# Queries made with channels on partitions, and the token sum as a column, in a linear attention

### What does this kernel compute?

```python
x = x + L0_attn(layernorm(x)); x = x + L0_ffn(layernorm(x))
x = x + L1_attn(layernorm(x)); x = x + L1_ffn(layernorm(x))

def L1_attn(X, W_in, b_in, W_out, b_out):        # D = 256
    QKV = jnp.einsum('bsd,ed->bse', X, W_in) + b_in
    Q, K, V = jnp.split(QKV, 3, axis=-1)
    Q = rope(Q, D // 2)      # first 128 channels turned in pairs (0,1), (2,3), ...
    K = rope(K, D // 2)
    A = jnp.sum(K / jnp.maximum(norm(K), 1e-12) * V, axis=-2)   # over the tokens
    Y = A[:, None, :] * Q
    return jnp.einsum('bsd,ed->bse', Y, W_out) + b_out + X
```

### What does the change do?

The queries of a batch are made as channels x tokens: the weights are the stationary side, and the bias is added by ScalarE in the eviction, which comes in two halves. The channel order is changed so that the two channels of a rotated pair lie on one partition, in two halves of the buffer, and GpSimd rotates 64 partitions x 512 columns. The key-value product is formed without the inverse norms, and the token sum is a product of its 128x128 blocks with the column of inverse norms, so that A comes out as a column. ScalarE and VectorE multiply the queries by that column while they split them, so the product yb and its transposes are gone. A small table is loaded besides, and some semaphores are merged.

```diff
@@ -429,6 +431,9 @@
             return t[:, b * n:(b + 1) * n].rearrange("p (k t) -> p k t", k=TOPK)
 
 
+        def pairs(buf):
+            return buf[:, :].rearrange("p (c n) -> p c n", c=KD)
+
         def hidden(g):
             return (bP, bG)[g % 2]
 
...
@@ -752,10 +757,15 @@
                 pool.wait_ge(b_ssm, b + 1)
                 ops.tensor_tensor(krn[:, :], ssm[:, :], mhalf[:, :], ALU.pow).then_inc(b_krn, 1)
                 pool.wait_ge(b_qev, b + 1)
-                rot = v2(qb, NT)[:, :, 0:P].rearrange("p t (e j) -> p t e j", e=2)
-                t1, t2 = (u[:, :].rearrange("p (t e j) -> p t e j", t=NT, e=2) for u in (qt1, qt2))
-                cb = c1r[:, 0].rearrange("p t (o j) -> p t o j", o=1).broadcast_to([P, NT, 2, 64])
-                rotate(rot, t1, t2, rot, cb, c1r[:, 1], b_qrot, b + 1).then_inc(b_qr, 1)
+                half = P // 2
+                q, t1, t2 = (pairs(u)[0:half] for u in (qb, qt1, qt2))
+                cos, sin = (cs1t[0:half, i * S:(i + 1) * S] for i in range(2))
+                ops.tensor_tensor(t1, q, cos.rearrange("p (o n) -> p o n", o=1).broadcast_to([half, KD, S]), ALU.mult)
+                ops.tensor_tensor(t2[:, 0], q[:, 1], sin, ALU.mult)
+                ops.tensor_tensor(t2[:, 1], q[:, 0], sin, ALU.mult).then_inc(b_qrot, 1)
+                pool.wait_ge(b_qrot, b + 1)
+                ops.tensor_tensor(q[:, 0], t1[:, 0], t2[:, 0], ALU.subtract)
+                ops.tensor_tensor(q[:, 1], t1[:, 1], t2[:, 1], ALU.add).then_inc(b_qr, 1)
                 yield
                 yield
                 yield
...
@@ -969,12 +980,25 @@
                     ops.activation(v2(sqj, NT)[:, t, :], ps[:, 0:D], ACT.Square, accum_out=ssq[:, t:t + 1]).then_inc(b_ssq, 1)
                     yield
                 act.wait_ge(b_q, b + 1)
-                ops.activation(qb[:, :], bC[0], ACT.Copy).then_inc(b_qev, 1)
-                for _ in range(4):
-                    yield
+                if b >= 1:
+                    act.wait_ge(b_ylo, b)
+                else:
+                    act.wait_ge(c_in["b3"], 32)
+                for c in range(KD):
+                    ins = ops.activation(qb[:, c * S:(c + 1) * S], bC[0][:, c * S:(c + 1) * S], ACT.Identity,
+                                         bias=cs1t[:, 2 * S + c:2 * S + c + 1])
+                ins.then_inc(b_qev, 1)
+                for _ in range(3):
+                    yield
+                act.wait_ge(b_A, b + 1)
+                ops.activation(a_col[:, :], bS[1][:, 0:KD], ACT.Copy).then_inc(b_a, 1)
+                yield
 
             def mix(b):
-                transposed(yT_hi[:, :])
+                act.wait_ge(b_qr, b + 1)
+                act.wait_ge(b_a, b + 1)
+                for c in range(KD):
+                    ops.activation(yT_hi[:, c * S:(c + 1) * S], qb[:, c * S:(c + 1) * S], ACT.Copy, scale=a_col[:, c:c + 1]).then_inc(b_yhi, 1)
                 yield
                 yield
 
...
@@ -1342,7 +1366,7 @@
 
                 dve.wait_ge(b_ssq, at(b, NT, NT))
                 ops.tensor_scalar(ssm[:, :], ssq[:, :], NORM_EPS2, None, ALU.max).then_inc(b_ssm, 1)
-                k = v2(kvs, NT)[:, :, 0:P].rearrange("p t (e j) -> p t e j", e=2)
+                k = v2(kvs, NT)[:, :, 0:D].rearrange("p t (c n) -> p t c n", c=KD)[:, :, :, 0:P // 2]
                 t1, t2 = (u[:, :].rearrange("p (t e j) -> p t e j", t=NT, e=2) for u in (kt1, kt2))
                 cb = c1r[:, 0].rearrange("p t (o j) -> p t o j", o=1).broadcast_to([P, NT, 2, 64])
                 ops.tensor_tensor(t1, k, cb, ALU.mult)
...
@@ -1351,21 +1375,19 @@
                 ops.tensor_tensor(k[:, :, 0, :], t1[:, :, 0, :], t2[:, :, 0, :], ALU.subtract)
                 link(ops.tensor_tensor(k[:, :, 1, :], t1[:, :, 1, :], t2[:, :, 1, :], ALU.add))
                 yield
-                dve.wait_ge(b_krn, b + 1)
-                for t in range(NT):
-                    kv = v2(kvs, NT)[:, t, :]
-                    ops.scalar_tensor_tensor(out=v2(kvp, NT)[:, t, :], in0=kv[:, 0:D], scalar=krn[:, t:t + 1], in1=kv[:, D:2 * D],
-                                             op0=ALU.mult, op1=ALU.mult).then_inc(b_kvp, 1)
-                yield
-                dve.wait_ge(b_A, b + 1)
-                dve.wait_ge(b_qr, b + 1)
-                ops.tensor_tensor(v2(yb, NT), v2(qb, NT), bS[1][:, 0:D].rearrange("p (o n) -> p o n", o=1).broadcast_to([P, NT, D]),
-                                  ALU.mult).then_inc(b_y, 1)
+                kv = v2(kvs, NT)
+                ops.tensor_tensor(v2(kvp, NT), kv[:, :, 0:D], kv[:, :, D:2 * D], ALU.mult).then_inc(b_kvp, 1)
+                yield
                 yield
 
             def mix(b):
                 x = xB[b]
-                transposed(yT_hi[:, :], yT_lo[:, :])
+                for c in range(KD):
+                    h = slice(c * S, (c + 1) * S)
+                    dve.wait_ge(b_yhi, at(b, KD, c + 1))
+                    ins = ops.scalar_tensor_tensor(out=yT_lo[:, h], in0=qb[:, h], scalar=a_col[:, c:c + 1], in1=yT_hi[:, h].bitcast(F32),
+                                                   op0=ALU.mult, op1=ALU.subtract)
+                ins.then_inc(b_ylo, 1)
                 yield
                 dve.wait_ge(b_at, b + 1)
                 dve.wait_ge(b_xh, b + 1)
...
@@ -1698,6 +1718,9 @@
                 nc.tensor.matmul(ps, sel_r[:, :], br_r[:, row + a:row + z], start=True, stop=False)
                 return exact(ps, hT(hi, t), hT(lo, t), lambda k: wB(wb_hi, at_, k, width, a, z),
                              lambda k: wB(wb_lo, at_, k, width, a, z), KD, first=False)
+
+            def over_tokens(buf, k):
+                return buf[:, :].rearrange("p (t k n) -> p k t n", t=NT, k=KD)[:, k]
 
             turns = itertools.count(1)
             turn = {}
...
@@ -1730,31 +1753,41 @@
                     if t == 0:
                         pe.wait_ge(t_lo, turn["G", b])
                         if b >= 1:
-                            pe.wait_ge(b_y, b)
+                            pe.wait_ge(b_a, b)
                     exact_b((bS[1], bC[1])[t], cT_hi, cT_lo, t, O_WIN, 3 * D, D, 3 * D, 0).then_inc(b_kv, 1)
                     yield
                 small(b_qev, b + 1)
-                for t in range(NT):
-                    ins = exact_b(bC[0][:, t * D:(t + 1) * D], cT_hi, cT_lo, t, O_WIN, 3 * D, 0, D, 0)
+                for c in range(KD):
+                    ps = bC[0][:, c * S:(c + 1) * S]
+                    for k in range(KD):
+                        wh, wl = (wB(w, O_WIN, k, 3 * D, c * P, (c + 1) * P) for w in (wb_hi, wb_lo))
+                        xh, xl = (over_tokens(v, k) for v in (cT_hi, cT_lo))
+                        nc.tensor.matmul(ps, wh, xh, start=k == 0, stop=False)
+                        nc.tensor.matmul(ps, wh, xl, start=False, stop=False)
+                        ins = nc.tensor.matmul(ps, wl, xh, start=False, stop=k == KD - 1)
                 ins.then_inc(b_q, 1)
                 yield
                 yield
                 yield
-                pe.wait_ge(b_kvp, at(b, NT, NT))
+                pe.wait_ge(b_kvp, b + 1)
+                pe.wait_ge(b_krn, b + 1)
                 pe.wait_ge(b_ssq, at(b, NT, NT))
-                for t in range(NT):
-                    ins = nc.tensor.matmul(bS[1][:, 0:D], ones[:, :], v2(kvp, NT)[:, t, :], start=t == 0, stop=t == NT - 1)
+                for c in range(KD):
+                    for t in range(NT):
+                        ins = nc.tensor.matmul(bS[1][:, c:c + 1], v2(kvp, NT)[:, t, c * P:(c + 1) * P], krn[:, t:t + 1],
+                                               start=t == 0, stop=t == NT - 1)
                 ins.then_inc(b_A, 1)
                 yield
 
             def mix(b):
-                pe.wait_ge(b_y, b + 1)
-                transposed(("Y", b), yb)
-                yield
-                pe.wait_ge(t_lo, turn["Y", b])
+                yield
+                pe.wait_ge(b_ylo, b + 1)
                 small(b_x, b + 1)
                 for t in range(NT):
-                    ins = exact_b(bC[0][:, t * D:(t + 1) * D], yT_hi, yT_lo, t, O_WOUT, D, 0, D, 3 * D)
+                    ps = bC[0][:, t * D:(t + 1) * D]
+                    nc.tensor.matmul(ps, sel_r[:, :], br_r[:, 3 * D:4 * D], start=True, stop=False)
+                    ins = exact(ps, lambda k: yT_hi[:, k * S + t * P:k * S + (t + 1) * P], lambda k: yT_lo[:, k * S + t * P:k * S + (t + 1) * P],
+                                lambda k: wB(wb_hi, O_WOUT, k, D, 0, D), lambda k: wB(wb_lo, O_WOUT, k, D, 0, D), KD, first=False)
                 ins.then_inc(b_at, 1)
                 yield
 
...
@@ -1807,7 +1840,8 @@
 
 
 def channel_order():
-    return np.concatenate([np.arange(0, D // 2, 2), np.arange(1, D // 2, 2), np.arange(D // 2, D)])
+    h = D // 2
+    return np.concatenate([np.arange(0, h, 2), np.arange(h, h + P // 2), np.arange(1, h, 2), np.arange(h + P // 2, D)])
 
 
 def pack_weights(i):
...
@@ -1836,7 +1870,8 @@
```

(42 more changed lines are left out.)

### What did one profiled run look like?

The page is one execution under the profiler, slowest core; times in us unless marked ns, Lnnn a source line. Parts: engine busy times, 40 slices in busy tenths (PEclk is TensorE's granted clock), DMA queues, the critical chain, the costliest instruction groups (busy, mean ns, idle before and its releaser), DMA issues.

```text
span 654.4 us, 10436 instructions
## 1 busy us (share of the span) xinstructions
PE 510.9 (78%) x3538; PEld 411.6 (63%) x3538; DVE 416.6 (64%) x1048; ACT 275.7 (42%) x587; POOL 296.2 (45%) x394
## 2 busy tenths in 40 slices
PE   3667789887888888787777879983559888898866
PEld 2534456555565656656477879872448777887765
DVE  4632647667575767667386747991576777886542
ACT  2425363644637363642533347641123233433222
POOL 4355532616455362621434536983674554422200
PEclk9666979999999999998999999998598999999988
DMA  8700000110201010100264345336211110100000
GB/s 293 315 2 17 3 32 1 50 18 1 67 1 49 1 35 17 35 18 1 55 216 131 75 117 157 98 81 203 63 33 33 49 41 10 50 16 18 17 1 32
DMA packets 32020, 40.10 MB, mean 61 GB/s; under 512 B 9856, under 2 KB 28032, under 8 KB 31072
## 3 DMA queue, kind: packets, MB, share of 16 engines
q1 hardware_dynamic: 26304, 25.83, 11.9%
q0 software_dynamic: 4432, 9.33, 5.6%
q10 hardware_dynamic: 1232, 4.26, 1.9%
HBM read 27.25 MB, written 12.03 MB: 60 GB/s over the span
## 4 chain that ended last, share of the span: by engine, by line
PE 53%; DVE 22%; ACT 10%; POOL 5%; issue 5%; DMA 4%; another core or an unknown queue 0%; SPq 0%; ACTq 0%; DVEq 0%; POOLq 0%
PE bank_p L1405 4%; PE bank_c L1506 4%; PE bank_s L1405 4%; ACT pT L865 3%; DVE nmx L1095 3%; PE bank_s L1535 3%; PE bank_c L1487 3%; PE bank_g L1409 3%; PE bank_p L1409 2%; PE bank_g L1411 2%; PE bank_g L1410 2%; PE bank_p L1411 2%; PE bank_p L1410 2%; PE bank_p L1781 2%; DMA xt<-h_rows,tb_x 2%
## 5 line engine op out<-in xcount | busy, mean ns | idle before, releaser
L865 ACT ACTIVATE pT<-bank_s 128x512 f32<-128x512 f32 x128 | 69.5, 596 | 38.9 <-PE bank_s L1535 38.2
L1095 DVE TENSOR_REDUCE nmx<-bank_c 128x2 f32<-128x512 f32 x70 | 48.0, 685 | 34.3 <-PE bank_c L1506 24.8
L565 POOL TENSOR_TENSOR rt<-raw,rope_sb 128x384 f32<-128x384 f32 x14 | 14.0, 998 | 89.8 <-ACT raw L797 82.7
L675 POOL DMA_INDIRECT xt<-h_rows,tb_x x39 | 38.7, 992 | 33.0 <-DMA tb_x<-row_ids 14.5
L1506 PE MATMUL bank_c<-kT,qT 64*128 64x256 f32 x140 | 36.1, 339 | 17.3 <-DVE nmx L1095 15.8
L1506 PEld LDWEIGHTS bank_c<-kT,qT 64*128 64x128 f32 x140 | 21.8, 194 | 37.2 <-DVE nmx L1095 29.2
L1535 PE MATMUL bank_s<-qT,kT 64*128 64x512 f32 x128 | 36.7, 517 | 9.4 <-ACT pT L865 6.5
L1095 DVE TENSOR_REDUCE nmx<-bank_s 128x2 f32<-128x512 f32 x53 | 34.3, 682 | 11.4 <-PE bank_s L1506 7.3
L728 POOL DMA_INDIRECT yg<-y_rows,row x32 | 31.4, 981 | 18.8 <-DMA y_rows<-yt 10.2
L1016 DVE TENSOR_TENSOR mh_lo<-bank_s,mh_hi 128x512 fp32r<-128x512 f32 (+1 forms) x42 | 27.2, 647 | 17.0 <-ACT mh_hi L785 16.9
L1487 PE MATMUL bank_c<-pT,vv 128*32 128x256 f32 x512 | 35.5, 397 | 1.4 <-ACT pT L865 1.2
(11 more groups left out here) (300 smaller groups left out, 1782.4 us busy)
## 6 DMA issues: line engine op xcount, KB each, us to landing
y_rows<-yt SPq DMA_DIRECT2D x39, 128.0 KB, 2.2
we_raw<-in_w_e SPq DMA_DIRECT2D x4, 1216.0 KB, 13.8
xL<-in_x SPq DMA_DIRECT2D x8, 256.0 KB, 2.9
xW<-in_x SPq DMA_DIRECT2D x8, 256.0 KB, 2.8
h_rows<-hB SPq DMA_DIRECT2D x8, 256.0 KB
x_mid<-xW SPq DMA_DIRECT2D x8, 256.0 KB, 2.3
xB<-x_mid SPq DMA_DIRECT2D x8, 256.0 KB, 4.3
out_y<-xB SPq DMA_DIRECT2D x8, 256.0 KB, 2.3
```

The costliest lines, as they stand in the source:

```text
L675: ops.indirect_dma_start(xt[i % 4][:, :], None, h_d[:, :], bass.IndirectOffsetOnAxis(ap=tb_x[:, i:i + 1], axis=0)).then_inc(m_in[i % 4], 16)
L865: ops.activation(probs(a, h, tc), bS[h], ACT.Exp).then_inc(a_exp, 1)
L1095: ops.tensor_reduce(dst, first_bank(b, u).rearrange("p (st n) -> p st n", st=NT), AX.X, ALU.max, negate=True).then_inc(a_max, 1)
```

### How fast was the old version?

| | |
|---|---|
| device time, median of 3 | 660.74 us (655.87 to 666.05) |
| the profiled execution's own time | 656.21 us |
| its span | 654.4 us |
| mean granted TensorE clock | 0.936 |
| TensorE matmul / weight load busy | 78% / 63% |
| VectorE, ScalarE, GpSimd busy | 64%, 42%, 45% |
| 520 to 560 us: matmul, VectorE, ScalarE, GpSimd busy | 34.60, 30.77, 14.88, 21.24 us of 40 |

### What did the forecast say?

The prediction took the last stage's TensorE-VectorE chain, eight periods of about 20.7 us, as the bound: 0.9 us saved in each gives 7 us, adjusted for ends and contention, 660.7 - 7.5 = 653 us, 8 times in 10 between 645 and 659.5.

### Did it help?

Run time went up by 2.6%.

The changed kernel took 677.31 us (median of 4 runs, 674.02 to 679.6) against 661.86 us for the kernel before: ratio 1.0261, 95% interval 1.0173 to 1.0349. The ratios given here with an interval compare fast runs alone and are not the quotients of the medians (677.31 / 661.86 is 1.023). The changed kernel is 15.5 us slower, where 653 us was forecast; that it is slower is clear of the noise, that it is slower by over 2% is not. The profiled execution took 679.6 us, its span is 677.8 us, its mean granted clock 0.901 (0.936 before).

The account below looks back on a forecast made before the run.

Parts of the forecast that it names:

- 0.9 us saved in each period: Last stage's chain, eight periods of about 20.7 us: yb's four transposes (0.44 us) and one kvp product (0.5 us) go.
- the one on what is added: GpSimd's rotation, 64 partitions with twice the elements: 3.0 us becomes 5 us, ending near 556.5, before queries are wanted near 559.
- strongest rival: Last stage: longer rotation slows VectorE's hD and dhT_lo, delays scaled queries; 1.5 us a period over the gain, near 665.
- The bookkeeping on TensorE: Last stage's chain: yb's four transposes, 0.44 us at 538.65, are removed from each period.

### Why was the prediction wrong?

The prediction was 653 us, from 0.9 us saved in each period of the last stage, a period being the time from one batch to the next: 0.44 us for the transposes of yb and 0.5 us for one of two products of keys and values, both gone from the chain. The kernel took 677.31 us against 661.86.

**The main cause is that the longer query rotation on GpSimd lies beside VectorE's block of key rotation, product of keys and values (kvp) and normalised rows for the feed-forward (hD), and holds it up; TensorE, which transposes hD next, then waits 1.91 us instead of 0.83, and, as its token sum now moves one column in each matmul, its clock falls to 1.2 GHz in every period.** With one wait added, so that GpSimd begins the same rotation only after hD, and nothing else changed, the kernel took 650.12 us, a ratio of 0.988 to the kernel before instead of 1.026. With the rotation of half the tokens it took 655.13 us (0.997). With the longer rotation put alone into the kernel before, that took 672.29 us (1.023). The rest of the change (the bias in the eviction, the merged semaphores, the table) stood in the run with the added wait too, so none of the loss is left for it.

**The step that failed** was the one on what is added: the rotation "is hidden, save that it lies longer beside VectorE's work". Its length was foreseen (5 us estimated, 4.8 us measured from 565.11 to 569.88), and so was that nobody needs the queries sooner: held back by 1.9 us, it cost nothing. What was priced at next to nothing is the overlap. VectorE's instructions there didn't slow down a little. The second half of the key rotation is 0.29 us of work; it took 0.83 us behind a GpSimd operation of 0.81, and 1.38 behind one of 1.37. kvp took 1.11 us instead of 0.69, the two halves of hD 1.54 us instead of 0.73. So the block grew from 4.07 to 5.16 us, where it was to shrink by 0.5. The prediction's strongest rival did name this: the longer rotation would slow hD (and a VectorE split behind it, which took 0.70 us before and after) and bring the queries late, at 1.5 us a period, which it put near 665 us. The block's part of that came, the lateness did not, and the clock stood in neither sum.

The Trainium skill has this in "SBUF — State Buffer", section "Who interferes with whom": a VectorE instruction with two inputs in SBUF contends with a GpSimd instruction that reads SBUF. Who comes second, it says, is blocked for the whole of the other's instruction. The trace agrees: the VectorE row ends 0.15 us behind the GpSimd row, behind one of 0.81 us as behind one of 1.37. The warning stood in the trace of the kernel before, where two VectorE operations of one shape and one line apart took 0.29 and 0.83 us; the prediction did not draw on it.

**The clock was not in the sum at all**, and it is the larger part: 6.99 us instead of 4.46 from the transposes of hC to the keys, 2.5 us in each period, against 1.1 us for the block. It comes in every period only with both parts of the change. Ahead of the fall TensorE waited 1.9 us for hD, ran four transposes at full clock and began the eight token-sum matmuls of one column; within these the clock fell (1.00 up to 570.00 us, 0.50 from 570.50), and what followed a wait of 0.5 us went on at the lower level. With those eight moving 128 columns each, behind the same long wait, the granted clock from 520 to 600 us was 0.98 instead of 0.84 and the kernel took 664.34 us (ratio 1.0144); with the short rotation and the one-column matmuls it was 0.98 too. Each trace has seven transposes of hC, which take 0.6 us at full clock and about 1 us or more at the lower one; of the seven, this many ran at the lower clock: 7 in the changed kernel, 4 with 128 columns in its token sum, 2 with half its rotation, none with both of these, 2 with the rotation begun after hD (both before 500 us, at the start of the stage); 1 in the kernel before, 5 in it with the longer rotation alone (where the wait is 2.44 us), 1 in it with the narrow token sum alone. In the kernel before, the one-column matmuls alone cost 0.5% (661.01 us against 657.23, ratio 1.005), in a period here and there. Of these matmuls the prediction counted only the time, which is indeed hidden.

The Trainium skill describes, in "TensorE: Matmul & The Clock Gate", section "HAM oscillation — how this bites in real kernels", a loop whose wait recurs and which starts at the lower clock each time. The trace shows such a loop; but the 1.9 us wait stands there with 128 columns too, and behind it the clock held in three periods of seven, so here the wait alone doesn't decide. What does, beyond these two parts of the change, no run here shows.

**What was right.** The bookkeeping on TensorE: without yb's transposes the stretch from the transposes of hC to the keys is 4.45 us at full clock where it had been 4.88. One kvp product for two saves, 0.83 against 1.17 us beside a rotation of the old length, and 0.69 with none beside it. With half the rotation the period is 20.11 us against 20.67, so 0.56 us is saved and not 0.9: kvp gives 0.34 and not 0.5, the output product starts about 0.15 us late, and hD takes 0.07 us more. With the rotation out of the way it is 19.44 us, 1.2 us less, since the waits that the old kernel had there are gone as well. The ratio 0.988 on the old 661.86 us would be 654 us, close to the forecast, though partly by that last gain, which the forecast didn't have. The place of the rotation costs three times the forecast gain: 3.8% of the old time, from 1.026 to 0.988, each ratio against its own runs of the kernel before.

Per period the traces give +3.2 us. From the first to the seventh transposes of hD it is 124.97 us before and 143.27 after, 18.3 us in six periods (one of the old ones, at a lower clock, was 21.6 us long). The profiled executions differ by 23.4 us, the medians by 15.5: that of the kernel before was near its fastest (656.21 us), that of the changed one its slowest (679.6). 4 us of the 23.4 lie before the first keys leave PSUM (470.1 and 474.1 us), which the change hardly touches and no experiment looked at.

### What carries over to other kernels?

Work moved to or lengthened on GpSimd isn't free because GpSimd has idle time and nobody waits for its result: ask which VectorE instructions run beside it, and if one of those is on the chain, price it at the full length of the GpSimd operation that it may have to sit out, as a 0.29 us instruction here took 1.38, or put the GpSimd work elsewhere in the period. A trace shows the risk before the change: look for VectorE instructions of equal shape and unequal length. And when matmuls in a waiting stretch are made narrow, look at the granted clock of what follows, although their own time is hidden: here the narrow form took the changed kernel from a ratio of 1.014 to 1.026, and repeating the column to 128 was hidden as well.

### What did the runs show that was not expected?

- Eight fp32 token-sum matmuls took 0.95 us with 1 column and 1.06 us with 128 columns, both at full clock (in the kernels that rotate half the tokens); the 1.16 us of the changed kernel is that of a stretch in which the clock fell. TensorE waits for the split behind them either way (0.72 and 0.61 us), so the wide form is hidden. It took the changed kernel from a ratio of 1.0261 to 1.0144, about 8 us of 660 (the medians, 677.31 and 664.34 us, each have runs of the kernel before of their own, 661.86 and 657.23 us, so the ratios are compared).
- A part costs more in the one kernel than in the other. In the kernel before, the long rotation alone costs 2.3% and the narrow sum alone 0.5%; taking either one back from the changed kernel recovers 1.2% (the sum) or 2.9% (the rotation). The intervals reach 0.4 to 0.9% to either side, so the times alone are a weak sign; the traces are the stronger one, as the lower clock comes in every period only when both are there.
- One wait added to the changed kernel made it 3.8% of the old time faster (1.0261 to 0.9877). GpSimd's five operations took less as well: the third 0.72 us instead of 1.16.
